# Output projection: the feed-forward weight quantised beside tiles 4 to 11, one each, instead of beside tiles 3 to 7

**Profiler page.** One profiled execution on the slowest core, in us unless ns is written; L12 is line 12 of the kernel. 1 busy time (PEld: TensorE's weight loads), 2 busy tenths in 40 slices (PEclk: granted clock), 3 DMA queues, 4 the chain that ended last, 5 costly groups with the idle time before them and its releaser, 6 DMA issues. The chain is left out here.

```text
span 2504.2 us, 35283 instructions
## 1 busy us (share of the span) xinstructions
PE 2403.2 (96%) x13050; PEld 1921.0 (77%) x13065; DVE 1621.0 (65%) x2673; ACT 1188.3 (47%) x2287; POOL 885.3 (35%) x930
## 2 busy tenths in 40 slices
PE   7999999999999999999999799999899999999797
PEld 6888888887888878888888678888678787878443
DVE  4433333337898898988988586444355656565797
ACT  3111111117999999999999521110142323131398
POOL 0121221214666666666666321111011101010497
PEclk9999999999999999999999899999889999999899
DMA  6333333343444444444543544433202212212365
GB/s 225 128 118 128 125 126 112 107 138 112 118 114 110 110 118 111 116 108 107 127 104 91 171 178 156 160 135 135 101 30 80 89 72 81 79 59 76 122 239 202
DMA packets 236297, 301.67 MB, mean 120 GB/s; under 512 B 15456, under 2 KB 156768, under 8 KB 236128
## 3 DMA queue, kind: packets, MB, share of 16 engines
q1 hardware_dynamic: 236128, 299.43, 37.6%
HBM read 165.15 MB, written 117.44 MB: 113 GB/s over the span
## 5 line engine op out<-in xcount | busy, mean ns | idle before, releaser
L837 POOL TENSOR_SCALAR prob<-prob,factor 128x640 f32<-128x640 f32 (+7 forms) x512 | 377.7, 751 | 287.1 <-DVE factor L811 286.8
L805 DVE TENSOR_REDUCE neg_max<-ps_s 128x1 f32<-128x640 f32 (+7 forms) x512 | 386.1, 754 | 91.2 <-PE ps_s L730 84.9
L777 ACT ACTIVATE prob<-ps_s,neg_max 128x640 f32<-128x640 f32 (+7 forms) x512 | 382.2, 747 | 60.1 <-DVE neg_max L805 54.2
L815 DVE TENSOR_TENSOR pT_lo<-ps_t,pT_hi 128x512 fp32r<-128x512 f32 x576 | 382.0, 679 | 4.2 <-ACT pT_hi L784 3.5
L727 PE MATMUL ps_s<-kT,qT 128*128 128x512 f32 (+2 forms) x1536 | 382.1, 359 | 0.8
L784 ACT ACTIVATE pT_hi<-ps_t 128x512 fp32r<-128x512 f32 x576 | 336.9, 601 | 15.0 <-PE ps_t L741 10.7
L727 PEld LDWEIGHTS ps_s<-kT,qT 128*128 128x128 f32 x1536 | 269.2, 189 | 60.8 <-issue 10.8
L741 PE MATMUL ps_t<-ident_r,prob_words 128*128 128x128 f32 x2304 | 270.3, 248 | 6.1 <-DVE pT_lo L815 2.7
L756 PE MATMUL ps_o<-pT_hi,v_sb 128*128 128x512 f32 x576 | 260.1, 452 | 1.2 <-ACT y_both L789 0.9
L741 PEld LDWEIGHTS ps_t<-ident_r,prob_words 128*128 128x128 f32 x2304 | 230.8, 141 | 26.3 <-DVE pT_lo L815 3.5
L345 PE MATMUL ps_w<-xT_hi,w_qkv_hi 128*128 128x512 f32 x768 | 244.0, 399 | 0.7 <-DVE w_qkv_lo L484 0.7
(11 more groups left out here) (167 smaller groups left out, 4000.2 us busy)
## 6 DMA issues: line engine op xcount, KB each, us to landing
qT_all<-split SPq DMA_DIRECT2D x128, 256.0 KB, 2.5
qT<-qT_all SPq DMA_DIRECT2D x128, 256.0 KB, 3.1
x_in<-x SPq DMA_DIRECT2D x64, 512.0 KB, 3.4
x_in<-in_x SPq DMA_DIRECT2D x64, 256.0 KB, 3.8
kT<-kT_all SPq DMA_DIRECT2D x32, 512.0 KB, 6.7
y_low<-y_both SPq DMA_DIRECT2D x128, 128.0 KB, 2.2
yT<-y_sb SPq DMA_DIRECT2D x128, 128.0 KB, 2.9
x_res<-in_x SPq DMA_DIRECT2D x32, 512.0 KB, 3.4
```

The costliest lines, as they stand in the source:

```text
L777: nc.scalar.activation(probabilities(prob, n), ps_s[n % S_RING][:, 0:width(n)].rearrange("p (j k) -> p j k", k=P), ACT.Exp, bias=neg_max[: ...
L805: nc.vector.tensor_reduce(neg_max[:, n % ROWS:n % ROWS + 1], ps_s[n % S_RING][:, 0:width(n)], axis=AX.X, op=ALU.max, negate=True).then_inc ...
L815: nc.vector.tensor_tensor(pT_lo[:, k % PT, :], ps_t[k % T_RING][:], pT_hi[:, k % PT, :].bitcast(F32), ALU.subtract)\
L837: nc.gpsimd.tensor_scalar(row, row, factor[:, n % ROWS:n % ROWS + 1], 1.0, ALU.mult, ALU.mult).then_inc(p_normed, 1)
```

**Timings so far.**

| | before |
|---|---|
| time, median of 3 runs | 2506.59 us (2505.68 to 2508.27) |
| profiled execution | 2506.3 us, span 2504.2 us |
| TensorE matmul (PE) busy | 2403.2 us, 96% of the span |
| VectorE (DVE) busy | 1621.0 us, 65% |
| ScalarE (ACT) busy | 1188.3 us, 47% |
| GpSimd (POOL) busy | 885.3 us, 35% |
| output projection, its matmuls (L1027) | from 1421.4 to 1784.2 us in the span |

**Reference program.**

```python
x = _layernorm(x + _L0_attn_ref(x, Wq, Wk, Wv, Wo))   # ends in y @ Wo: the output projection
x = _layernorm(x + _L0_xattn_ref(x, ctx_1024, ...))
x = _layernorm(x + _L0_ffn_ref(x, L0_ffn_weight))

def _quant_e4m3(t):
    amax = jnp.max(jnp.abs(t)).astype(jnp.float32)
    scale = jnp.maximum(amax / E4M3_MAX, 1e-12)
    fp8 = (t.astype(jnp.float32) / scale).astype(jnp.float8_e4m3fn)
    return (fp8, scale)

def _L0_ffn_ref(x, weight):            # weight: 1024 x 1024, bfloat16
    w_fp8, w_scale = _quant_e4m3(weight)
    ...
    out2d = _scaled_mm(x_fp8, w_fp8.T, x_scale, w_scale)
```

**Change tried.** The constant that says where quantising starts goes from 3 to 4 and now counts tiles over the batches: step t = 4 to 7 of the first batch and 0 to 3 of the second take one weight tile each. Before, steps 3 to 7 of the first batch took 1, 2, 1, 2 and 2. The scale is still made at step 3. The copy of the last weight tile behind the loop goes, as a step now always follows.

```diff
-        QUANTISE_FROM = 3
+        QUANTISE_FROM = 4
...
         def weight_tiles(b, t):
 
-            if not isinstance(b, int) or b > 1 or t < QUANTISE_FROM:
-                return []
-            steps = NT - QUANTISE_FROM
-            return list(range((t - QUANTISE_FROM) * KD // steps, (t + 1 - QUANTISE_FROM) * KD // steps))
+            n = (b - 1) * NT + t - QUANTISE_FROM
+            return [n] if 0 <= n < KD else []
...
             run(act, step, 0)
-            for n in weight_tiles(1, NT - 1):
-                unload_weight(n)
...
-                if isinstance(b, int) and b == 1 and t == QUANTISE_FROM:
+                if b == 1 and t == QUANTISE_FROM - 1:
                     weight_scale()
...
-                if isinstance(b, int) and b == 1 and t == QUANTISE_FROM:
+                if b == 1 and t == QUANTISE_FROM - 1:
                     pool.wait_ge(f_row_amax_ready, 1)
                     nc.gpsimd.partition_all_reduce(f_amax[:], f_row_amax[:], P, RMAX).then_inc(f_amax_ready, 1)
                     pool.wait_ge(f_inv_ready, 1)
```

**Estimate beforehand.** TensorE was taken to bound the output projection, so only its lost time counts: 7.1 us regained less 0.3 us for three more switches gives 6.8 us off 2506.59, so 2499.8 us, range 2497.8 to 2503.0.

**Effect.** Run time stayed within half a per cent, down by 0.26%.

| | before | after |
|---|---|---|
| time, median of 8 runs | 2506.14 us (2502.89 to 2508.27) | 2499.0 us (2497.74 to 2500.56) |
| ratio | | 0.9974, 95% interval 0.9965 to 0.9984 |
| profiled execution, span | 2506.3 us, 2504.2 us | 2497.74 us, 2495.6 us |
| projection, split of y for tile 3 to last matmul pair | 1446.08 to 1783.93: 337.85 us | 1444.03 to 1774.79: 330.76 us |

The change takes 7.1 us off the median. The last row measures the stage, in the profiled executions, from a mark that comes ahead of the change in all kernels here: y_hi (the high part of y) of tile 3 on ScalarE, which starts once tile 1 has been multiplied. From there to the last pair of matmuls the stage is 337.85 - 330.76 = 7.09 us shorter, as much as the median gained. The profiled span differs by 8.6 us: this execution had come to the mark 2.05 us earlier, and behind the projection it lost about 0.5 us.

A forecast was written before the change was run, and what follows sets the result against it.

The forecast's parts named there:

- The sum of what TensorE lost, 7.1 us: Projection, 11 us holding the f_q wait: less 3.4 us for 15 product matmuls and 0.5 for eight transposes, 7.1 lost.
- Where the late start comes from: Before tile 4: after the all-reduce GpSimd starts f_e only at 1468.13; VectorE idles 4.50 us, TensorE 5.15 us.
- Three more switches between product matmuls and transposes: Projection: 64 transposes beside eight tiles instead of five, about 0.1 us per added switch, 0.3 us off the gain.
- the 6.8 us predicted: Whole kernel: net gain, 7.1 us regained less 0.3 us for added switches, off the median of 2506.59 us.
- The forecast way to end slower: Tile 5: GpSimd delays tile 2's reciprocal deviation, the stall returns; about 2507.5 us, little weight, slower by over 0.2% 0.04.
- its slack: End of tile 4: the split of tile 5 should be ready near 1477.7, before tile 4 ends at 1479.2.

**Why the prediction was right.**

**The main cause: the split of y for tile 4 no longer waits behind the first quantised weight tile, which GpSimd delivers late after the all-reduce.** That split (y_lo) is the low part of y, without which TensorE can't begin the tile. The median went from 2506.14 to 2499.0 us where 2499.8 was predicted, inside the range of 2497.8 to 2503.0. In the projection alone the time from a common mark ahead of the change to the last matmul pair went from 337.85 to 330.76 us, 7.09 us less. With the scale still made one step ahead of the first weight tile (the lead), but the old 1, 2, 1, 2, 2 weight tiles per step put back, the kernel took 2497.71 us against 2506.37 us of the kernel before; with one weight tile per step (the spread), but the scale made in the same step as the first of them, it took 2505.53 us, which is no difference. So the gain comes from the lead and not from the spread.

- **The sum of what TensorE lost, 7.1 us, was nearly right, and its error is known.** It came from counting the matmuls in the 11 us that held the wait: 15 product matmuls at the normal pace and eight transposes. But two of the 15 belong to the pair begun at 1467.65, before that stretch; at the normal pace of 0.45 us a pair only about 0.1 us of its time lay inside, and it was counted whole. Read from row to row, from the last pair of tile 3 to the seventh pair of tile 4, the loss is 7.47 us (11.21 us before against 3.74 us for the same work in the changed kernel), and with the lead alone the projection was 7.45 us shorter.
- **The parts of that sum do not add up as savings.** The counted stretch held the wait of 5.15 us and, behind it, 3.9 us at a granted clock of 0.50. When extra matmuls filled the wait in the old kernel and the clock stayed at 1.00, the stage got only 0.70 us shorter, in a single execution: tile 4 went 1.45 us faster (11.02 instead of 12.47 us), and tile 5 then waited for its split of y, as VectorE was busy 10.69 of 11 us there with two weight tiles. With the lead alone VectorE's step with two weight tiles was as full, and TensorE was busy through it.
- **Where the late start comes from was read right, and a run confirmed it.** GpSimd sat idle for 7.45 us behind the all-reduce, then made f_e, the exponents of the first weight tile; VectorE waited 4.50 us for them. With the all-reduce replaced by a copy, in the old order and spread, f_e started 0.49 us after the copy, the kernel took 2500.07 us, and the projection was 5.39 us shorter. The old order alone still cost 2.06 us against the lead alone with the same spread; the prediction did not separate that.
- **Three more switches between product matmuls and transposes were put at 0.1 us each.** The stage of the changed kernel, with eight of them, was 0.36 us longer than that of the lead alone, with five: 0.12 us per switch. That term held. The undercount of 0.37 us (7.47 - 7.1), less the 0.06 us that the switches cost above the 0.3 us forecast, is about the difference between the 6.8 us predicted and the 7.09 us measured.
- **The forecast way to end slower happened, and its slack covered it.** It was that GpSimd's idle time would hold back the reciprocal deviation of tile 2 instead, with it VectorE's normalisation, and with that the split of tile 5. The idle time (7.09 us after the change) did move there, and the normalisation waited 2.49 us. But the split was ready at 1475.30, 1.65 us before TensorE came to the end of tile 4 at 1476.95 and 2.08 us before its first matmul of tile 5 at 1477.38. Shifted by the 2.05 us between the marks, the split and the end of tile 4 are at 1477.35 and 1479.0, where 1477.7 and 1479.2 were forecast.

**What to carry to other kernels.**

When an engine stops in an in-order pipeline, look for what stands in front of the instruction it waits for, and follow that to the engine that is really late; here TensorE waited on VectorE, VectorE on GpSimd, and the cure was to give the late work one step of lead, not to spread it. Idle time that can't be removed can be moved to where a consumer has slack, and the slack is to be worked out beforehand (here 1.5 us by the forecast, 1.65 us measured). And a loss counted on one engine (here a clock that fell to 0.50) isn't a saving until the next engine in the chain is known to be ready earlier as well.

**What the runs showed of the hardware that was not expected.**

Behind the one all-reduce over the partitions, GpSimd issued nothing for 6.71 to 7.45 us in the five kernels that have it, although VectorE already had the result 0.4 us after it began (begun at 1460.30, read at 1460.72 before the change); behind a copy in its place the next instruction came after 0.49 us. What GpSimd does in that time no run here shows. The Trainium skill, GPSIMD Engine Reference, section 2.1 Instruction dispatch, says that the first call of a freshly loaded GpSimd kernel costs about 6 us more with no instruction visible in the profile; the trace agrees in that no instruction shows, and its time is near that size, but it stands behind the all-reduce, and that it is such a load was not tried.

VectorE's last rounding operation (f_q, two inputs from SBUF) takes 2.03 us in the seven steps of the changed kernel that have an f_e of the next weight tile on GpSimd beside it, and 1.23 us in the last one, which has none. Timeline of VectorE, then of GpSimd:

```profile
1539.43 2.03 DVE L1151 SCALAR_TENSOR_TENSOR f_q<-f_e,f_v 128x1024 bf16<-128x1024 f32 x1
...
1550.88 1.23 DVE L1151 SCALAR_TENSOR_TENSOR f_q<-f_e,f_v 128x1024 bf16<-128x1024 f32 x1
```

```profile
1538.57 1.82 POOL L1180 TENSOR_SCALAR f_e<-f_in,f_inv_scale 128x1024 f32<-128x1024 bf16 x1
```

The f_e ends at 1540.39 (1538.57 + 1.82), 0.96 us after f_q began, and f_q takes 0.80 us longer. The Trainium skill, SBUF — State Buffer, section SBUF: two separate sides, says that a VectorE operation with two SBUF inputs and a GpSimd operation that reads SBUF hold a shared port by turns, the later one waiting for the earlier to end. The trace agrees in size: 0.80 us lost against 0.96 us of overlap by GpSimd's rough span. It cost nothing in the changed kernel, as VectorE had time to spare: after six of these seven it soon waits 2.5 us for TensorE, and after the first 1.12 us.
